# First loads, edge ranks and pair steps of a two-layer graph kernel, in another order

### What is the reference?

```python
def L0(x, H, adj, W, W_ind, a_node, a_gn, a_ge, fcW, fcb, av):
    h = x @ W
    s = leaky_relu(h @ a_node, 0.2)
    alpha = softmax(where(H.T[None] > 0, s[:, None, :], NEG), -1)     # 64 edges x 1024 nodes
    agg = einsum('ben,bnf->bef', alpha, h)
    beta = sigmoid((h @ a_gn)[:, None, :] + (agg @ a_ge)[:, :, None])
    all_he = elu(beta[..., None] * h[:, None] + (1 - beta[..., None]) * agg[:, :, None])
    industry = einsum('nm,bmf->bnf', adj / max(adj.sum(-1), 1)[:, None], x @ W_ind)
    score = lambda f: tanh(f @ fcW + fcb) @ av
    coefs1 = softmax(where(H[None] > 0, score(elu(agg))[:, None, :], NEG), -1)
    g = einsum('bne,benf->bnf', coefs1, all_he)
    pair = stack([industry, g], 2)
    return einsum('bnk,bnkf->bnf', softmax(score(pair), -1), pair)
x = layernorm(x + L0(x, ...))
x = layernorm(x + L1(x, adj, Wh, bh, W_out, b_out))    # 8 heads and an output layer over 1024 x 1024 scores
```

### What was edited?

The edge mask is loaded ahead of x, x has a semaphore for each pair of batches, and the transposed adjacency follows x on the SyncE queue in place of the ScalarE queue. The counts and ranks stand among the transposes of x. The row masks and sums 0 and 1 move from among the projections to behind them. The 16 small edge products move behind the first pair transpose; the maxima over edges take the copies and splits between them. In the steps behind the slot loop hidden(q + 1) stands ahead of scores(q). GpSimd adds x and industry tile by tile, earlier.

```diff
@@ -243,11 +243,15 @@
             sp.dma_start(ident[:], a["consts"][:, 0:P]).then_inc(s("consts_in"), 16)
             sp.dma_start(tri[:], a["consts"][:, P:P + E]).then_inc(s("consts_in"), 16)
             sp.dma_start(slot_no[:], a["consts"][:, P + E:P + 2 * E]).then_inc(s("consts_in"), 16)
-            for b in range(B):
-                sp.dma_start(x_nat[:, :, b, :], a["x"][b].rearrange("(t p) f -> p t f", p=P)).then_inc(s("x_in"), 16)
             for half in range(2):
                 sp.dma_start(mask_t[half * E:half * E + E, :], a["HT"]).then_inc(s("ht_in"), 16)
-            sp.dma_start(mask_n[:], a["H"].rearrange("(t p) e -> p t e", p=P)).then_inc(s("ht_in"), 16)
+            for b in range(B):
+                sp.dma_start(x_nat[:, :, b, :], a["x"][b].rearrange("(t p) f -> p t f", p=P)).then_inc(s(f"x_in{b // 2}"), 16)
+            for bp in range(BP):
+                sp.wait_ge(s(f"x_in{bp}"), 32)
+            for t in range(T):
+                sp.dma_start(adjT[:, t, :], a["adjT"][t * P:t * P + P, :]).then_inc(s("adjT_in"), 16)
+            sp.dma_start(mask_n[:], a["H"].rearrange("(t p) e -> p t e", p=P)).then_inc(s("wo_in"), 16)
 
             for t in range(T):
                 if t >= 2:
@@ -299,8 +303,6 @@
             act.dma_start(bh[:], a["bhT"]).then_inc(s("wo_in"), 16)
             for half in range(2):
                 act.dma_start(b_out[half * F:half * F + F, :], a["b_out"]).then_inc(s("wo_in"), 16)
-            for t in range(T):
-                act.dma_start(adjT[:, t, :], a["adjT"][t * P:t * P + P, :]).then_inc(s("adjT_in"), 16)
 
             for q in range(1, 2 * BP, 2):
                 act.wait_ge(s("xt_made"), q + 1)
@@ -314,19 +316,21 @@
 
 
             for i in range(1, T * BP, 2):
-                if i in (1, 5):
-                    degree(i // 4)
                 act.wait_ge(s("proj_made"), i + 1)
                 act.activation(proj[:, i // BP, i % BP, :], ps[:, i % 4, 0:WCOL], ACT.Copy).then_inc(s("proj_out1"), 1)
 
+            degree(0)
+            degree(1)
             act.wait_ge(s("wh_in"), 32)
             for h in range(HEADS):
+                if h == 4:
+                    degree(2)
                 if h:
                     act.wait_ge(s("w_square"), h)
                 act.activation(tmp_b[:, 0, 0:F], w_all[:, h, 0:F], ACT.Square, accum_out=w_norm[:, h:h + 1]).then_inc(s("w_square"), 1)
             act.wait_ge(s("w_square"), HEADS)
             act.activation(w_norm[:], w_norm[:], ACT.Sqrt).then_inc(s("w_norm"), 1)
-            for t in range(2, T):
+            for t in range(3, T):
                 degree(t)
 
             for bp in range(BP):
@@ -359,7 +363,7 @@
                         act.activation(tanh_of(q, c, r), ps[:, 2 + 2 * (k % 2) + r, :], ACT.Tanh, bias=fc_b[:]).then_inc(s("pair_tanh"), 1)
 
             pair(0)
-            act.wait_ge(s("se_made"), 1)
+            act.wait_ge(s("se_made"), 2)
             pair(1)
 
 
@@ -594,9 +598,19 @@
 
             nc.tensor.matmul(ps[0:F, 4, 0:2], w_t[:], w_cols[:], start=True, stop=True)
             nc.tensor.matmul(ps[F:P, 4, 0:2], w_t[:], w_cols[:], start=True, stop=True).then_inc(s("wa_made"), 1)
-            pe.wait_ge(s("x_in"), 16 * B)
+            pe.wait_ge(s("mask_t_made"), 1)
             pe.wait_ge(s("ones_made"), 1)
+            for c in range(2):
+                last = nc.tensor.matmul(ps[0:E, 6 + c, :], ones[0:E, 0:E], mask_t[0:E, c * HALF:c * HALF + HALF], start=True, stop=True)
+            last.then_inc(s("cnt_made"), 1)
             for q in range(2 * BP):
+                if q == 4:
+                    pe.wait_ge(s("eff_made"), 1)
+                    for c in range(2):
+                        last = nc.tensor.matmul(ps[0:E, 6 + c, :], tri[0:E, :], tmp_a[0:E, 1, c * HALF:c * HALF + HALF], start=True, stop=True)
+                    last.then_inc(s("rank_made"), 1)
+                if q % 2 == 0:
+                    pe.wait_ge(s(f"x_in{q // 2}"), 32)
                 if q >= 4:
                     pe.wait_ge(s(f"xt_out{q % 2}"), (q - 4) // 2 + 1)
                 for i in range(4):
@@ -613,15 +627,6 @@
                 nc.tensor.matmul(ps[:, i % 4, 0:WCOL], x_t[:, i % BP, i // BP * P:i // BP * P + P], w_block[:],
                                  start=True, stop=True).then_inc(s("proj_made"), 1)
 
-            pe.wait_ge(s("mask_t_made"), 1)
-            pe.wait_ge(s("ones_made"), 1)
-            for c in range(2):
-                last = nc.tensor.matmul(ps[0:E, 6 + c, :], ones[0:E, 0:E], mask_t[0:E, c * HALF:c * HALF + HALF], start=True, stop=True)
-            last.then_inc(s("cnt_made"), 1)
-            pe.wait_ge(s("eff_made"), 1)
-            for c in range(2):
-                last = nc.tensor.matmul(ps[0:E, 6 + c, :], tri[0:E, :], tmp_a[0:E, 1, c * HALF:c * HALF + HALF], start=True, stop=True)
-            last.then_inc(s("rank_made"), 1)
             pe.wait_ge(s("rank_out"), 1)
             pe.wait_ge(s("proj_out0"), T * BP // 2)
             pe.wait_ge(s("proj_out1"), T * BP // 2)
@@ -676,14 +681,9 @@
             pe.wait_ge(s("fc_in"), 80)
             nc.tensor.matmul(ps[:, 5, :], fc_w[0:F, :], he_r[:], start=True, stop=True).then_inc(s("he_hid"), 1)
             pe.wait_ge(s("he_tanh"), 1)
-            for b in range(B):
-                nc.tensor.matmul(ps[0:E, 7, b:b + 1], agg_t[:, b * E:b * E + E], a_ge[:], start=True, stop=True)
-                nc.tensor.matmul(ps[0:E, 7, 8 + b:9 + b], tmp_b[:, 1, b * E:b * E + E], av[:], start=True, stop=True)
             pe.wait_ge(s("av_all_made"), 1)
             nc.tensor.matmul(ps[:, 6, :], av_all[:], tmp_b[:, 1, 0:BF], start=True, stop=True).then_inc(s("se_made"), 1)
-
             pe.wait_ge(s("av_row"), 2)
-            pe.wait_ge(s("edge_parts"), 2)
             pe.wait_ge(s("ind_out"), T)
 
             def pair_transpose(q):
@@ -720,8 +720,13 @@
                 last.then_inc(s("pair_score"), 1)
 
             pair_transpose(0)
+            for b in range(B):
+                nc.tensor.matmul(ps[0:E, 7, b:b + 1], agg_t[:, b * E:b * E + E], a_ge[:], start=True, stop=True)
+                last = nc.tensor.matmul(ps[0:E, 7, 8 + b:9 + b], tmp_b[:, 1, b * E:b * E + E], av[:], start=True, stop=True)
+            last.then_inc(s("se_made"), 1)
             pair_hidden(0)
             pair_transpose(1)
+            pe.wait_ge(s("edge_parts"), 2)
             pair_scores(0)
             pair_hidden(1)
             pair_scores(1)
@@ -792,12 +797,13 @@
             pe.wait_ge(s("f_extra_read"), 2 * FAST_SLOTS + 1)
             pe.wait_ge(s("f_th"), FAST_SLOTS + 1)
             pair_transpose(2)
+            pair_hidden(2)
             for q in range(2, 8):
-                pair_hidden(q)
                 if q >= 3 and q < 7:
                     pe.wait_ge(s("g_final"), q - 2)
                 if q < 7:
                     pair_transpose(q + 1)
+                    pair_hidden(q + 1)
                 pair_scores(q)
 
             pe.wait_ge(s("pair_wgt"), 1)
@@ -950,7 +956,7 @@
                         make_y(v + 1, 1, next_out)
 
             pe.wait_ge(s("x1_ready"), 2)
-            pe.wait_ge(s("wo_in"), 80)
+            pe.wait_ge(s("wo_in"), 96)
             pe.sem_inc(s("scores"), 1)
             pe.sem_inc(s("projected"), 1)
             pe.sem_inc(s("h_made"), 2)
@@ -1049,42 +1055,46 @@
                 r = slice(half * F, half * F + F)
                 v.tensor_copy(w_block[r, 2 * P + half:2 * P + half + 1], ps[r, 4, 1:2])
                 link(v.tensor_copy(node_block[r, half * F:half * F + F], ps[r, 4, 0:1].to_broadcast([F, F])))
-            dve.wait_ge(s("wb_in"), 64)
-            v.nop().then_inc(s("w_ready"), 1)
-
-            for q in range(0, 2 * BP, 2):
+            def transposed(q):
                 dve.wait_ge(s("xt_made"), q + 1)
                 v.tensor_copy(x_t[:, q // 2, 0:HALF], ps[:, q % 4, :]).then_inc(s("xt_out0"), 1)
-            def mask_adj(t):
-
-                dve.wait_ge(s(f"adj_in{t % 2}"), 16 * (t // 2 + 1))
-                v.tensor_scalar(adj_mask[:, t, :], tmp_d[:, t % 2, :], 0.0, MASKED, ALU.is_equal, ALU.mult).then_inc(s("mask_made"), 1)
-
-
-            for i in range(0, T * BP, 2):
-                if i in (0, 4):
-                    mask_adj(i // 4)
-                dve.wait_ge(s("proj_made"), i + 1)
-                v.tensor_copy(proj[:, i // BP, i % BP, :], ps[:, i % 4, 0:WCOL]).then_inc(s("proj_out0"), 1)
-
-            dve.wait_ge(s("ht_in"), 48)
+
+            dve.wait_ge(s("ht_in"), 32)
             v.tensor_scalar(mask_t[:], mask_t[:], 0.0, None, ALU.is_gt).then_inc(s("mask_t_made"), 1)
             dve.wait_ge(s("mask_t_made"), 1)
             link(v.tensor_scalar(edge_bias[:], mask_t[:], -MASKED, MASKED, ALU.mult, ALU.add))
-            mask_adj(2)
-
             dve.wait_ge(s("cnt_made"), 1)
             v.scalar_tensor_tensor(tmp_a[0:E, 1, :], ps[0:E, 6:8, :].rearrange("p a b -> p (a b)"), 0.0, mask_t[0:E, :], ALU.is_equal, ALU.add).then_inc(s("eff_made"), 1)
```

(95 more changed lines are left out.)

### Where does the old version spend its time?

The page is one execution under the profiler, slowest core; times in us unless marked ns, Lnnn a source line. Parts: engine busy times, 40 slices in busy tenths (PEclk is TensorE's granted clock), DMA queues, the critical chain, the costliest instruction groups (busy, mean ns, idle before and its releaser), DMA issues.

```text
span 2177.5 us, 38559 instructions
## 1 busy us (share of the span) xinstructions
PE 1932.9 (89%) x9575; PEld 961.6 (44%) x9582; DVE 1514.3 (70%) x2686; ACT 1551.0 (71%) x2406; POOL 1377.8 (63%) x817
## 2 busy tenths in 40 slices
PE   4977666379999999999999999999999999999994
PEld 3443222144454454454444445445445444444442
DVE  3538998767776676776677677667767767766676
ACT  3204444278887887887888788888878878887883
POOL 0025998246766766776676676666766766676673
PEclk9978998689999999999999999999999999999997
DMA  7100000044544544554454454444444454454543
GB/s 194 39 0 0 0 0 1 10 78 82 105 83 78 103 90 77 96 97 77 92 101 77 85 106 79 92 92 86 92 85 93 87 99 84 82 100 78 90 90 65
DMA packets 635425, 166.91 MB, mean 77 GB/s; under 512 B 631920, under 2 KB 633200, under 8 KB 635376
## 3 DMA queue, kind: packets, MB, share of 16 engines
q1 hardware_dynamic: 628672, 160.90, 39.6%
q10 hardware_dynamic: 6704, 5.40, 0.9%
HBM read 13.13 MB, written 2.10 MB: 7 GB/s over the span
## 4 chain that ended last, share of the span: by engine, by line
PE 71%; DVE 9%; issue 8%; POOL 4%; ACT 3%; SPq 2%; DMA 1%; DVEq 1%; ACTq 0%; POOLq 0%
PE ps L826 16%; PE ps L839 12%; PE ps L855 11%; PE ps L859 11%; PE ps L873 6%; PE ps L866 3%; PE ps L891 3%; PE ps L639 2%; POOL adjT L1552 2%; DVE pt L1377 2%; PE ps L880 2%; POOL tmp_d L1548 2%; DVE onorm L1388 2%; ACT probs L447 2%; PE ps L881 1%
## 5 line engine op out<-in xcount | busy, mean ns | idle before, releaser
L1365 DVE CUSTOM_DVE_ANT_0 masked<-ps,adj_mask,cur_scale 128x1024 f32<-128x1024 f32 x576 | 739.0, 1283 | 437.8 <-PE ps L826 299.4
L1597 POOL TENSOR_TENSOR d_lo<-probs,d_hi 128x1024 f16<-128x1024 f32 x288 | 614.5, 2134 | 228.7 <-ACT d_hi L456 208.2
L1589 POOL TENSOR_SCALAR zm<-zc 128x512 f32<-128x512 f32 x144 | 276.3, 1919 | 325.3 <-issue 265.4
L826 PE MATMUL ps<-ax,y_hi 128*128 (+1 forms) x1152 | 344.5, 381 | 1.7 <-ACT ax L545 1.1
L826 PE MATMUL ps<-ax,y_lo 128*128 (+1 forms) x1152 | 344.0, 380 | 0.0
L447 ACT ACTIVATE probs<-masked,neg_max 128x1024 f32<-128x1024 f32 x288 | 330.2, 1147 | 4.8
L447 ACT ACTIVATE probs<-masked,shift 128x1024 f32<-128x1024 f32 x288 | 327.4, 1137 | 0.8 <-DVE shift L1369 0.5
L839 PE MATMUL ps<-ident,probs 128*128 128x128 f32 x2304 | 302.6, 274 | 28.1 <-DVE pt L1377 26.2
L456 ACT ACTIVATE d_hi<-probs 128x1024 f16<-128x1024 f32 x288 | 304.2, 1056 | 19.9
L839 PEld LDWEIGHTS ps<-ident,probs 128*128 128x128 f32 x2304 | 264.0, 141 | 105.4 <-DVE pt L1377 55.5
L859 PE MATMUL ps<-pt,xs 128*64 128x512 f32 x1152 | 278.4, 602 | 5.5
(11 more groups left out here) (253 smaller groups left out, 2418.8 us busy)
## 6 DMA issues: line engine op xcount, KB each, us to landing
pt_hi<-d_hi SPq DMA_TRANSPOSE x288, 3.2
pt_lo<-d_lo SPq DMA_TRANSPOSE x288, 3.3
adjT<-in_adjT ACTq DMA_DIRECT2D x8, 512.0 KB, 10.5
tmp_d<-in_adj SPq DMA_DIRECT2D x8, 512.0 KB, 3.5
x_nat<-in_x SPq DMA_DIRECT2D x8, 256.0 KB, 7.4
out<-x SPq DMA_DIRECT2D x4, 512.0 KB, 4.5
w_all<-in_WhT ACTq DMA_DIRECT2D x2, 256.0 KB, 6.0
w_out<-in_W_out ACTq DMA_DIRECT2D x2, 256.0 KB, 7.2
```

Of the source, the lines that this page charges most:

```text
L826: last = nc.tensor.matmul(ps[:, 2 * (t % 2) + c, :], at(y, v % 2, slice(t * P, t * P + P)), at(ax, batch_of(v, out_unit), slice(c * HALF, ...
L1365: nc.vector.tensor_tensor_reduce(out=masked[:, t % 2, :], in0=ps[:, 2 * (t % 2):2 * (t % 2) + 2, :].rearrange("p a b -> p (a b)"), in1=adj ...
L1589: g.tensor_scalar(zm[:, cc, :], zc[:, cc, :], 0.0, -0.99, ALU.min, ALU.mult).then_inc(s("zm"), 1)
L1597: g.tensor_tensor(d_lo[:, t, :], probs[:, t, :], d_hi[:, t, :], ALU.subtract).then_inc(s("d_lo"), 1)
```

### How fast was the old version?

| what | us |
|---|---|
| time, median of 3 (2178.77 to 2184.11) | 2178.94 |
| the profiled execution's own time / its span | 2179.38 / 2177.5 |
| first transpose of x begins | 20.32 |
| adjacency's first use begins (row 0: mask and sum) | 33.21 |
| first transpose of the edge softmax (L657) begins | 71.74 |
| slot loop's last products on GpSimd end (L1552) | 367.9 |
| one copy of a transposed pair (L1202) | 1.24 |
| one step's hidden products (L708), four of 512 columns | 1.99 at best, 3.6 to 3.8 at the lower clock |
| last pair score ends | 396.0 |

### What was predicted before the run?

The prediction took the 420 us ahead of the main loop as one chain of stages, where savings come off the end. Start -7, middle -6.5, end +2 sum to -11.5 us off 2178.94: 2167.5 us, range 2160 to 2174.5.

### What happened to the run time?

Change in run time: -0.76%.

The changed kernel took 2164.73 us (median of six runs, 2163.14 to 2166.43), the kernel before 2180.93 us in six runs (2178.77 to 2184.11): 16.2 us less, a ratio of 0.9924 with a 95% interval of 0.9912 to 0.9937. The profiled execution took 2163.55 us with a span of 2161.5 us, 16.0 us shorter than the span of before (2177.5 us).

The account below looks back on a forecast made before the run.

Parts of the forecast that it names:

- The start: Ahead of the main loop: projections end at about 40 instead of 48.6, row sums slide 8 to 9 us earlier; 7 us net.
- the 8 us of counts and ranks: In the start: moving this TensorE work brings little more, because the last row sum of adjacency is needed next.
- The deduction of 2 us for an idle, slow TensorE: In the start: TensorE will idle for the row sums and run slowly for a while; 2 us taken off the gain.
- The middle: Up to the slot loop: score product at about 145, not 149.69; first slot's selection about 6.5 us earlier; pair 1's scores last.
- The end: Behind the slot loop: hidden(q+1) waits for its transpose's copy, 5.3 us a step against 4.69; about 2 us lost.
- The way to be slower: Single queue delays adjacency: row sums some 3 us later, middle wins nothing, end loses 5: 2187 us; slower 0.04.

### Why was the prediction right?

The time fell by 16.2 us, to 2164.73 us, where 11.5 us less and 2167.5 us were forecast, inside the range of 2160 to 2174.5. The main cause is that two waits for other engines' order of work went away: the projections no longer stop for adjacency rows (with the loads and ranks in their new order, 9.1 us by the traces, and 2170.9 us against 2181.8 us when the start was changed alone), and between the edge aggregates and the slot loop VectorE and TensorE work side by side instead of in turn (10.1 us by the traces). 2.65 us were given back behind the slot loop. Executions with the same start reach the edge aggregates up to 3.7 us apart, so the 9.1 us of this one pair of traces are less certain than the 10.1; over six traces with the changed start they are 5.9 to 9.6.

**The start: the projections would end at about 40 instead of 48.6, the row sums would slide with them by 8 to 9 us and end last.** Right: the projections ended at 39.5 (at 41.3 to 41.6 in five of the six other traces with the changed loads), and the chain of waits runs through the reloads and sums of adjacency to 59.3, then through the first exponential to TensorE at 61.88. That the last sum came 8.6 us earlier is in part luck. It did not simply slide: before, six sums stood behind the projections, began at 53.30 behind ScalarE's squares of the weights and took 13.4 us up to the start of the last one; in the changed kernel all eight stand there, begin at 39.81 and take 18.3 us, and the squares are done between them. With only the first two row masks and sums moved behind the projections in the kernel before, the trace gained 4.5 us and the time fell by 8.2 us to 2173.61 us; with the ranks put back behind the projections in the changed kernel it stayed at 2162.44 us. So the 8 us of counts and ranks brought nothing once the sums end last, as was forecast. How the rest of the start's gain divides between the order of loads and the ranks' not standing behind VectorE's wait for row mask 2 was not isolated.

**The deduction of 2 us for an idle, slow TensorE.** Right in kind and, taken alone, nearly in size. TensorE did idle, 11.1 us ahead of the softmax's transposes, the granted clock was 0.57 over 54 to 61.8 us, and the transposes took 1.97 us instead of 1.04 us. From there to the aggregates the changed kernel needed 67.3 us; with the ranks put back behind the projections TensorE idled only 1.1 us, its transposes took 1.09 us, and the stretch took 65.6, so the idle time costs 1.7 us. Against the kernel before, with 66.5 us, only 0.8 were lost, because TensorE had idle time of its own in that stretch (busy for 65.2 us of it). And the row sums' 8.6 us had become 9.9 at the transposes, because before TensorE's own sum over neighbours had been the later one there. So 9.1 us in place of 7, a difference that is no larger than the spread of executions.

**The middle: 6.5 us, from the score product's earlier start and the overlap of maxima with pair work, with pair 1's scores last.** Right in its parts and in what ends last, too small in its size: of the terms of the sum this one was furthest off, 6.5 us against 10.1. Putting the 16 small products back cost 3.5 us, putting VectorE's old order back 5.5 us, where the forecast left about 2 for it. The 6.5 us stood for the first slot's selection. Counted from the edge aggregates, it came 9.8 us earlier, so the term was too small at its own mark already. Then pair 1's scores end last, as forecast, and the slots' first product, which follows them, came 7.8 us earlier. Another 2.4 us come behind that product, where the forecast has no term: from it to GpSimd's first weighting of a slot 12.52 us passed before and 10.16 in the changed kernel. Before, VectorE's selection came last, TensorE waited 2.19 us for it, and its granted clock was 0.56 over the 5 us that followed; in the changed kernel it does not wait there, and the clock was 1.00. With VectorE's old order put back the wait of 2.19 us returned and the stretch took 11.84 us. The forecast also missed 1.5 us from GpSimd: its addition of x and industry, in one piece of 8.8 us, held back a cast of VectorE's, which took 2.66 us before and 0.22 us in the changed kernel, where the addition is cut into eight pieces of 1.27 us during the sums over neighbours. The Trainium skill says as much in SBUF — State Buffer, "Who interferes with whom": casts can enter a mode that uses the ports shared with GpSimd, and the second to issue blocks until the first has finished. The traces agree: in four of them the cast ends 0.1 to 0.2 us after the addition.

**The end: a loss of about 2 us, 5.3 us a step instead of 4.7.** Right. Score groups stood 5.32 us apart (366.40, 371.72) against 4.69. A hidden product directly behind its own transposes waits 1.3 us for VectorE's copy; before, that copy ran while ScalarE's tanh was the limit. With the old order put back the stretch from the copy of pair 2 to the weighting shrank from 40.20 to 36.79 us and the kernel took 2162.81 us. Not all of these 3.4 us are the order's. In one step, in which TensorE had waited 3.46 us for VectorE's copy, the changed kernel's hidden product took 2.56 us and its scores 1.93, at a granted clock of 0.70; with the old order put back they took 1.99 and 1.06 at 1.00, behind a wait of 2.71 us. With the new order and the ranks put back that step ran at 1.00 behind the same 3.46 us, and the stretch took 38.94 us. So the order costs about 2.15 us, most of it three steps at 0.63 us more; why the clock was lower in that step in some traces and not in others stays open.

**The way to be slower, adjacency arriving too late on the single queue.** It did not come about: rows 0 and 1 were there when the projections ended, as VectorE's row mask started at 39.44, right behind its last copy of projections.

### What carries over to other kernels?

Where engines run fixed programs in order, look for an operation whose data come late and which stands ahead of work whose data are there: here two row sums among 32 projections, and two splits ahead of eight maxima. Ask of each stretch which chain ends last before pricing what was moved off an engine; 8 us of TensorE were worth nothing beside a chain of DMA reloads and sums, while a wait on the engine that starts the next stage costs twice, as a wait and then as a slower clock. Software pipelining has a direction: a product issued directly behind the transposes that it needs, in front of work that is ready, makes the copy between them visible.

### What did the runs show that was not expected?

GpSimd's first elementwise operation on two tensors starts some 7 us late without a wait that the trace shows. Timeline of the changed kernel, 55 to 135 us, GpSimd alone:

```profile
62.49 0.24 POOL L1548 MEMSET coef_sum<- 128x64 f32 x1
70.14 1.26 POOL L1551 TENSOR_TENSOR x_nat<-x_nat,x_t 128x512 f32<-128x512 f32 x1 [7.42 <-issue]
72.45 1.27 POOL L1551 TENSOR_TENSOR x_nat<-x_nat,x_t 128x512 f32<-128x512 f32 x1 [1.04 <-DVE x_t L1108]
```

Before, the same gap of 7.06 us stood between the memory fill and the long addition, and pushed the addition onto VectorE's casts. Later operations of the kind start as soon as they are released. The Trainium skill's GPSIMD Engine Reference, "Instruction dispatch", states that the first call to freshly loaded code pays about 6 us with no instruction in the profile; the gaps here, 6.68 to 7.57 us in nine traces, agree in kind, and no run here shows that code loading is what fills them.

The 32 projections took 14.16 us in some traces (the kernel with only the sums moved, the changed one, the one with the products put back) and 15.72 to 16.15 us in the five others with the changed loads, with the first few at about half pace; the clock column reads 1.00 over 26 to 28 us in the changed kernel and in the one with the old order behind the slot loop, one of each kind, so the granted clock as the profile shows it does not explain them, and what slowed them stays open.
